# Layer stack: the same instructions in another step order on all four compute engines

### What does this kernel compute?

```python
DIM, DEPTH, HEADS, DIM_HEAD, WINDOW = 128, 6, 16, 64, 32      # x: (16, 256, 128)
def attn_layer(x, Wqkv, qs, ksc, Wo):
    q, k, v = (sh(t) for t in jnp.split(x @ Wqkv, 3, -1))
    q, k = l2norm(q) * qs, l2norm(k) * ksc
    q = q * cos * scale + rotate_half(q) * sin * scale
    k = k * cos / scale + rotate_half(k) * sin / scale
    out = local_attention(q, k, v)          # softmax over 64 keys of two windows
    return out.transpose(0, 2, 1, 3).reshape(b, n, INNER) @ Wo
def ffn_layer(x, g, bln, W1, b1, W2, b2):
    xn = (x - mu) / jnp.sqrt(var + 1e-05) * g + bln
    a, gate = jnp.split(xn @ W1 + b1, 2, -1)
    return a * jax.nn.gelu(gate, approximate=False) @ W2 + b2
for i in range(DEPTH):
    x = attn_layer(shift_tokens(x), ...) + x
    x = ffn_layer(shift_tokens(x), ...) + x
```

### Which lines change?

Every number of `AT` that is not equal in both versions is a planned time only. The instructions, their operands and the semaphores are the same; what differs is the order in which each engine issues them. `PERIOD` in the plan goes from 35.695 to 36.994, the rotation of the PSUM banks stays in the same order of uses except that `v` 0 to 3 sit elsewhere in time, and the steps of the next part that are woven into the last turn come later in the order.

```diff
-        PERIOD = 35.695
+        PERIOD = 36.994
         AT = {
-            "proj": (0.000, 0.872, 2.180, 8.329, 11.672, 12.544, 16.361, 23.875),
-            "square": (1.062, 2.006, 3.493, 11.794, 13.274, 13.845, 19.783, 25.074),
-            "ss": (1.707, 3.893, 5.143, 13.123, 16.226, 19.329, 21.377, 27.570),
-            "root": (2.429, 4.615, 7.793, 13.845, 16.948, 20.116, 23.076, 28.292),
-            "scale": (4.493, 6.351, 10.887, 15.576, 18.679, 21.977, 26.082, 31.169),
+            "proj": (0.000, 1.413, 2.390, 8.643, 12.800, 15.590, 18.839, 24.842),
+            "square": (1.062, 3.015, 3.493, 9.810, 13.967, 17.413, 20.042, 27.347),
+            "ss": (1.707, 3.893, 5.143, 15.021, 16.229, 20.049, 20.687, 27.992),
+            "root": (2.429, 4.615, 6.215, 15.743, 18.703, 21.663, 24.623, 29.488),
+            "scale": (4.493, 6.351, 11.199, 17.474, 21.287, 23.394, 26.567, 31.797),
...
-            "sin": (6.215, 9.393, 15.445, 18.548, 21.716, 26.822, 29.892, 31.954),
-            "v": (6.315, 28.159, 32.184, 34.805),
-            "add": (8.336, 11.124, 18.066, 20.769, 24.676, 28.835, 31.819, 35.357),
+            "v": (5.383, 25.819, 28.745, 36.017),
...
+            "sin": (7.815, 9.186, 17.343, 20.303, 23.263, 28.128, 31.088, 33.543),
+            "add": (10.414, 10.676, 18.833, 21.937, 26.903, 29.927, 32.715, 35.713),
...
-            "flip": (10.129, 15.878, 19.127, 23.439, 26.364, 29.903, 33.056, 37.439),
+            "flip": (11.331, 14.318, 19.921, 24.069, 28.309, 32.917, 37.971, 40.797),
...
-            "shift": (29.443, 33.282, 42.696, 45.247),
+            "shift": (28.592, 34.876, 44.738, 46.073),
...
-            "exp": (34.042, 36.053, 44.164, 48.432),
-            "sum": (35.565, 38.002, 47.232, 49.418),
+            "exp": (34.670, 36.681, 46.206, 47.541),
+            "sum": (36.551, 39.301, 48.843, 50.429),
...
-            "out": (55.632,),
-            "xadd": (59.557,),
...
-            "rstd": (61.836,),
...
-            "up": (64.726, 66.034, 67.006),
...
-            "down": (69.186,),
-            "xdone": (70.919,)}
-        AT["tables"], AT["weights"] = (-13.068,), (max(AT["move"]) + 0.1,)
+            "out": (57.351,),
+            "xadd": (61.148,),
...
+            "rstd": (63.217,),
...
+            "up": (66.821, 67.693, 68.934),
...
+            "down": (71.593,),
+            "xdone": (73.205,)}
+        AT["tables"], AT["weights"] = (-20.765,), (max(AT["move"]) + 0.1,)
```

More of the change, by code:

```diff
@@ L638, in layer_stack @@
             in_made=1, in_kept=1, out_ready=1, out_made=1, out_read=1)
-        PERIOD = 35.695
+        PERIOD = 36.994
         AT = {
-            "proj": (0.000, 0.872, 2.180, 8.329, 11.672, 12.544, 16.361, 23.875),
-            "square": (1.062, 2.006, 3.493, 11.794, 13.274, 13.845, 19.783, 25.074),
-            "ss": (1.707, 3.893, 5.143, 13.123, 16.226, 19.329, 21.377, 27.570),
-            "root": (2.429, 4.615, 7.793, 13.845, 16.948, 20.116, 23.076, 28.292),
-            "scale": (4.493, 6.351, 10.887, 15.576, 18.679, 21.977, 26.082, 31.169),
-            "cos": (5.743, 8.944, 16.826, 17.458, 19.929, 24.065, 28.170, 34.617),
-            "sin": (6.215, 9.393, 15.445, 18.548, 21.716, 26.822, 29.892, 31.954),
-            "v": (6.315, 28.159, 32.184, 34.805),
-            "add": (8.336, 11.124, 18.066, 20.769, 24.676, 28.835, 31.819, 35.357),
-            "vkeep": (9.005, 31.906, 34.578, 37.235),
-            "flip": (10.129, 15.878, 19.127, 23.439, 26.364, 29.903, 33.056, 37.439),
-            "keep": (10.785, 17.235, 20.261, 24.065, 26.990, 30.529, 35.044, 38.179),
-            "scores": (25.223, 26.800, 40.869, 42.882),
-            "shift": (29.443, 33.282, 42.696, 45.247),
-            "move": (32.526, 37.855),
-            "exp": (34.042, 36.053, 44.164, 48.432),
-            "sum": (35.565, 38.002, 47.232, 49.418),
[L661 to L664, removed]
-            "out": (55.632,),
-            "xadd": (59.557,),
-            "xflip": (60.441,),
-            "stats": (60.849,),
-            "rstd": (61.836,),
-            "xn": (62.628,),
-            "xnflip": (63.636,),
-            "xnT": (64.044,),
-            "up": (64.726, 66.034, 67.006),
-            "gelu": (65.844, 67.233, 68.068),
-            "hh": (66.472, 68.121, 68.585),
-            "down": (69.186,),
-            "xdone": (70.919,)}
@@ new lines, in layer_stack @@
+            "cos": (5.743, 7.136, 15.621, 19.441, 22.545, 25.959, 30.535, 34.105),
+            "sin": (7.815, 9.186, 17.343, 20.303, 23.263, 28.128, 31.088, 33.543),
+            "add": (10.414, 10.676, 18.833, 21.937, 26.903, 29.927, 32.715, 35.713),
+            "flip": (11.331, 14.318, 19.921, 24.069, 28.309, 32.917, 37.971, 40.797),
+            "vkeep": (11.549, 26.881, 36.215, 38.534),
+            "keep": (12.015, 18.567, 20.547, 24.695, 31.257, 35.206, 39.000, 42.154),
+            "scores": (26.796, 33.458, 43.354, 44.495),
@@ new lines, in layer_stack @@
+            "move": (27.501, 39.154),
+            "shift": (28.592, 34.876, 44.738, 46.073),
+            "exp": (34.670, 36.681, 46.206, 47.541),
+            "sum": (36.551, 39.301, 48.843, 50.429),
+            "pT": (40.256, 41.233, 50.771, 52.148),
+            "pTkeep": (40.987, 43.163, 51.502, 52.774),
+            "pv": (46.719, 48.866, 53.977, 54.905),
+            "okeep": (48.077, 53.941, 55.095, 56.570),
+            "out": (57.351,),
+            "xadd": (61.148,),
+            "xflip": (61.618,),
@@ L679, in layer_stack @@
+            "stats": (62.026,),
+            "rstd": (63.217,),
+            "xn": (64.211,),
+            "xnflip": (64.980,),
+            "xnT": (65.493,),
+            "up": (66.821, 67.693, 68.934),
+            "gelu": (67.883, 69.260, 69.996),
+            "hh": (68.400, 70.317, 70.708),
+            "down": (71.593,),
+            "xdone": (73.205,)}
+        AT["tables"], AT["weights"] = (-20.765,), (max(AT["move"]) + 0.1,)
         ORDER = [(at + PERIOD * i, i, step, n) for i in range(TURNS) for step, row in AT.items() for n, at in enumerate(row)]
```

### What did one profiled run look like?

The page is one execution under the profiler, slowest core; times in us unless marked ns, Lnnn a source line. Parts: engine busy times, 40 slices in busy tenths (PEclk is TensorE's granted clock), DMA queues, the critical chain, the costliest instruction groups (busy, mean ns, idle before and its releaser), DMA issues. The chain is left out here.

```text
span 828.9 us, 16526 instructions; the slowest of 8 cores (823.2 to 828.9 us)
## 1 busy us (share of the span) xinstructions
PE 611.9 (74%) x5928; PEld 391.2 (47%) x5952; DVE 637.4 (77%) x1333; ACT 441.0 (53%) x938; POOL 477.4 (58%) x526
## 2 busy tenths in 40 slices
PE   3000066898999999898999999996636978697795
PEld 1000023556565656565665656564413445465463
DVE  3999957888889888989889898987568665653445
ACT  0010034776767687777767677875225656364221
POOL 3633878778787869687787878691044514320000
PEclk9555578999999999999999999998668799899798
DMA  5810000010241041105102410101023000000000
GB/s 127 215 18 0 0 1 23 25 29 18 58 121 46 2 137 43 45 25 155 36 11 66 113 45 2 47 3 44 1 71 100 1 1 1 1 2 1 1 1 13
DMA packets 34368, 34.14 MB, mean 41 GB/s; under 512 B 6512, under 2 KB 26736, under 8 KB 34288
## 3 DMA queue, kind: packets, MB, share of 16 engines
q1 hardware_dynamic: 33424, 32.49, 14.5%
q10 hardware_dynamic: 864, 0.61, 0.2%
HBM read 21.81 MB, written 0.26 MB: 27 GB/s over the span
## 5 line engine op out<-in xcount | busy, mean ns | idle before, releaser
L755 POOL TENSOR_TENSOR stack_rn<-stack_ss,all_neg_half 128x8 f32<-128x8 f32 x96 | 168.1, 1751 | 53.7 <-DVE stack_ss L994 52.9
L761 POOL TENSOR_TENSOR stack_t<-stack_qn,stack_sinq 128x256 f32<-128x256 f32 x192 | 144.0, 770 | 10.6 <-DVE stack_qn L999 8.9
L810 ACT COPY early_QT<-stack_tr_ps 64x256 f32<-64x256 f32 x192 | 70.4, 367 | 65.0 <-PE stack_tr_ps L876 63.4
L864 PE MATMUL stack_q_ps<-early_wqk,stack_XT 128*128 128x512 f32 x192 | 100.4, 626 | 4.5 <-DVE stack_qn L999 3.2
L994 DVE TENSOR_REDUCE stack_ss<-stack_sq 128x8 f32<-128x512 f32 x96 | 65.3, 680 | 15.6 <-ACT stack_sq L795 15.6
L999 DVE SCALAR_TENSOR_TENSOR stack_qn<-stack_rn,stack_q_ps 128x512 f32<-128x512 f32 x96 | 65.4, 682 | 8.1 <-POOL stack_rn L755 8.0
L1007 DVE TENSOR_TENSOR stack_t<-stack_qn,stack_cosq 128x512 f32<-128x512 f32 x96 | 66.2, 699 | 4.6 <-PE stack_tr_ps L876 3.4
L889 PE MATMUL stack_s_ps<-early_KT,early_QT 128*64 128x64 f32 x1536 | 56.1, 227 | 17.2 <-ACT early_PT L824 11.5
L853 PE MATMUL stack_y_ps<-all_first_ident,all_X 128*128 128x128 f32 x4 | 1.3, 441 | 89.8 <-SPq L724 88.9
L876 PE MATMUL stack_tr_ps<-all_first_ident,stack_t 128*128 128x128 f32 x384 | 61.4, 283 | 7.1 <-DVE stack_t L1011 3.8
L766 POOL TENSOR_TENSOR stack_t<-stack_t 128x512 f32<-128x512 f32 x36 | 49.8, 1384 | 21.6 <-DVE stack_t L1007 19.8
(11 more groups left out here) (323 smaller groups left out, 1505.3 us busy)
## 6 DMA issues: line engine op xcount, KB each, us to landing
stack_V<-stack_V SPq DMA_DIRECT2D x24, 384.0 KB, 3.5
early_wqk<-in_wqkv SPq DMA_DIRECT2D x12, 512.0 KB, 6.6
early_wv<-in_wqkv SPq DMA_DIRECT2D x6, 512.0 KB, 9.5
early_wo<-in_wo SPq DMA_DIRECT2D x6, 512.0 KB, 10.9
early_w<-in_w SPq DMA_DIRECT2D x6, 341.0 KB, 10.2
stack_V<-stack_V SPq DMA_DIRECT2D x24, 64.0 KB, 3.2
early_w<-in_w SPq DMA_DIRECT2D x6, 192.0 KB, 7.4
late_moe_w_g<-in_moe_w_g SPq DMA_DIRECT2D x1, 1024.0 KB, 9.9
```

The source lines that it names most:

```text
L755: pool.tensor_tensor(rn[:, n, :], ss[:, n, :], neg_half[:, 0:8], ALU.pow).then_inc(rn_made.sem, 1)
L761: last = pool.tensor_tensor(o, x, s, ALU.mult)
L810: copy(QT[rows, 2 * g:2 * g + 2, 4 * t:4 * t + 4, h, :], tr_ps[rows, 0:2, :].rearrange("p c (w x) -> p c w x", x=W))
L864: mm(bank(step, n)[:], hT(n % 2), wqk[:, p, n // 2].rearrange("p c n -> p (c n)"), start=True, stop=True) \
```

### How fast was the old version?

| | |
|---|---|
| time, median of 3 runs | 830.38 us (829.43 to 831.38) |
| time of the profiled execution | 830.8 us |
| span of the profiled core | 828.9 us (cores 823.2 to 828.9) |
| busy share of the span | PE 74%, PE weight load 47%, DVE 77%, ACT 53%, POOL 58% |
| mean granted clock of TensorE | 0.889 to 0.891 of full on all cores |
| planned / traced period of a turn | 35.695 us / 37.9 us |

### What was predicted before the run?

A turn was taken as bound by order and waits across DVE, POOL and the feed-forward chain: 36.99 + 1.1 - 0.15 = 37.9 us, as before. With 0.05 us more per turn, twelve turns add 0.6 us: 831 us, range 819 to 842.

### What happened to the run time?

Faster: a run takes 0.99% less time than it did.

The kernel after takes 822.05 us (820.69 to 823.63) against 830.27 us (829.43 to 831.38): ratio 0.9901, 95% interval 0.9879 to 0.9922. It is faster by 1.0%, where practically no change at 831 us was forecast.

The account below looks back on a forecast made before the run.

Parts of the forecast that it names:

- a turn is set by order and waits and not by a full engine: Middle of the stack: DVE busy 159.5 and POOL 142.9 of 180 us, neither full; a turn takes 37.89 us against 35.695 planned.
- the new order takes away two DVE waits: Softmax on DVE: both sums ahead of the fourth sum of squares take out waits on ACT of 0.59 and 0.32 us.
- a packed stretch on POOL: POOL, fourth to eighth root: planned without a gap at 13.75 us, forecast some 15.0, making later steps 1.0 to 1.2 late.
- 1.1 - 0.15 = 0.95 us: Each turn against its 36.99 us plan: 1.1 us late after POOL's packed stretch, less 0.15 us ahead in the first 15 us.
- the fourth root comes late: POOL: putting both softmax sums first plans the fourth root at 15.74 us into the turn instead of 13.85.
- every turn counts the same, twelve times: All twelve turns of the stack: 37.9 us each as before, 0.05 us more allowed for each, together +0.6 us.
- The way to the other side: Turns: 1.3 us more plan slack soaks up late roots, chunks wait less for ACT; 37.3 us a turn, 823 us; faster 0.40.

### Why was the prediction wrong?

The main cause of the 1.0% is the place of one instruction in ACT's queue, the fourth exponential of the softmax in a turn. ACT ran its instructions in order, and in the kernel before this exponential and the fourth square stood behind copies of results that PE had not delivered: the exponential started 14.57 us into the turn and the square 3.85 us after its projection had started; in the new order it was 11.63 us and 1.16 us. The turn of the stack fell from 37.89 to 37.28 us. With the exponential alone put back behind the copies in the new kernel, its sum on DVE and the fourth root on POOL came 0.70 us later, a turn took 37.96 us, and the whole gain of the turn was gone. In the old kernel, the square alone moved forward let the exponential start 0.41 us earlier and gave a turn of 37.49 us; one projection moved back on PE, so that PE reaches the transposition sooner, let it start 0.76 us earlier and gave 37.16 us. The square is not the cause: in the new order its sum of squares starts only 4.6 us after it, and with the square early and the exponential late nothing was gained. The Trainium skill (Perfetto Trace Analysis, Per-engine timelines) says that ACT, DVE and GpSimd are strict FIFO. The trace agrees: ACT stood idle for 1.76 us, then ran the copies, and only then the square, whose input had been started 3.85 us earlier.

That a turn is set by order and waits and not by a full engine: right. DVE is busy for the same 637.4 us in both kernels, and the same instructions gave turns of 37.16 to 41.6 us by order alone.

That the new order takes away two DVE waits, on ACT's square and exponential, by putting both softmax sums first: wrong in its cause. The third of the softmax sums stood in front of the fourth sum of squares before, too (12.02 and 14.25 us into the turn); only the fourth moved. The waits were read off DVE, where they end (0.59 and 0.32 us), and not followed into ACT's queue, where the order of ACT makes them. The sum in front pays only because the exponential is early. With the sum first and the exponential late, the old kernel's turn grew to 41.6 us, and the new kernel's turn was as long as the old one's.

That a packed stretch on POOL, from the fourth to the eighth root, would take 15.0 us and pass 1.1 us of lateness on to each turn: this is the term that put the sum at 37.9 us, and it was sized wrong. The stretch took 14.31 us. The 15.23 us of the old stretch were put down to slow roots and carried over, but the old stretch holds only one slow root (2.05 us; the one of 2.01 us begins where it ends), and so does the new one (2.02 us, the others 1.63 to 1.65). The old stretch was longer through a wait of 0.25 us, an addition that took 1.66 us and takes 1.28 us at its new place, and smaller parts. The turn ended only 37.28 - 36.99 = 0.3 us above its plan, where 1.1 - 0.15 = 0.95 us was forecast. That the fourth root comes late was right, 16.50 us into the turn instead of 15.02; but the inverse root of the feed-forward block, behind it on POOL, came 0.67 us earlier than before, since an addition of 1.66 us that stood in front of it now stands behind it. How much of the gain would be left without this change on POOL was not tested. Fewer slow roots are not needed for the gain: with the projection moved, roots as slow as before (1742 ns in the mean) went with a turn of 37.16 us.

That every turn counts the same, twelve times: wrong for the last, which holds steps of the next part. It fell from 43.6 to 41.4 us in the mean of the cores. With the projection moved and those steps planned 4 us later, the old kernel's last turn fell to 41.75 us; with the projection alone moved it stayed at 43.6.

The way to the other side that was named, more slack that soaks up late steps because every chunk waits less for ACT, 37.3 us a turn and 823 us, has the size that came and points at ACT. That slack does it is not shown: the early exponential does. It got no more than 0.40 because the lateness of POOL was taken to be sure. The time lay 9 us under the 831 us forecast, inside the range of 819 to 842 us.

The sum as measured: ten turns 10 x 0.61 = 6.1 us, last turn 2.2 us, start 0.7 us, less 1.5 us of stalls, is 7.5 us; the medians differ by 8.2 us. The remaining 0.7 us were not traced to the order.

### What carries over to other kernels?

A wait that a profile shows on one engine is to be followed to its releaser, and there into the queue: if the releaser's input had long been ready, what stood ahead of it held it up. Whether freeing it shortens the kernel depends on what it feeds: of the two instructions freed here, one had 4 us to spare. Where engines issue in order, an instruction whose result is wanted soon goes ahead of copies that wait for a busy engine, and two places can be tried, the blocked queue or the engine that feeds it late. A planned time for such an order is of use only for the order; whether a plan with a longer period is slower is settled by which waits its order makes, not by its length.

### What did the runs show of the hardware that was not expected?

An inverse root of the same 128x8 tile on POOL takes 1.63 to 1.65 us or 2.01 to 2.05 us, depending on where in the turn it stands: the same ones are slow in every turn of an order. What runs beside them to make them so was not isolated.

In the new order some cores lost time in single turns, up to 40.9 us instead of 37.3, where PE paused with no wait that the profile shows. The timeline of PE on core 2 of the kernel after, and its busy times in the ten microseconds around and in one microsecond behind the pause (span, PE, PEld, DVE, ACT, POOL, granted clock, DMA share, GB/s):

```profile
233.25 0.33 PE L876 MATMUL stack_tr_ps<-all_first_ident,stack_t 128*128 128x128 f32 x1 [2.56 <-issue]
```

```profile
226.00:236.00 10.00, 7.44 (x91) 4.81 (x92) 9.10 (x21) 6.66 (x14) 6.60 (x6) 0.89 0.52 156
```

```profile
234.50:235.50 1.00, 1.00 (x2) 0.00 (x0) 0.51 (x1) 0.96 (x3) 1.00 (x2) 0.50 0.11 25
```

PE stands still for 2.56 us inside a group of four transpositions, while the weights of the next layer move at a DMA share of 0.52. After the pause the granted clock fell: it was 0.50 from 234.5 to 235.5 us, which is 1.2 instead of 2.4 GHz. Cores 4 and 6 pause at the same instruction, for 2.02 and 1.75 us, and core 7 for 2.08 us at another, and on these three the granted clock stayed at 1.00 in the ten microseconds around. In the kernel before, and in those with its order of PE or nearly so, no turn of the first ten was longer by more than 0.4 us than the others, except with the sum moved first. The Trainium skill (Runtime: NRT & Kernel Launch, Instruction fetch mechanics) says that an engine's instruction memory is refilled in blocks of 16 KiB over a DMA queue of its own. The page of the profile agrees with the size: its instruction queue q8 moved 0.79 MB in 48 packets, 16 KB each. That such a block came late behind the weights fits the pause and its place, but is argued and was not tested; a busy DMA alone does not make it, since core 0 of the same kernel had a share of 0.57 in the same ten microseconds, and core 2 of the kernel before 0.77 in ten microseconds of its turn (229 to 239 us), with no such pause.
